# Reordering the long attention rows, the first rope moves and TensorE fillers in a macaron transformer block

### Which function is being tuned?

```python
x = x + 0.5 * ffn(layernorm(x))
x = x + attn(layernorm(x))
x = x + 0.5 * ffn(layernorm(x))

def attn(x):                     # 16 heads, 64 semantic + 64 rope features, values 128 wide
    scores = g * (qs @ ks.T) / 8 + (1 - g) * (rope(qg) @ rope(kg).T) / 8   # g = sigmoid(gate) per head
    return softmax(causal(scores)) @ v @ wo

def ffn(x):                      # top 2 of 16 routed experts (128 wide) and one shared expert (256 wide)
    out = sum over the two best e of combine[e] * (silu(x @ Wu[e]) * (x @ Wg[e])) @ Wd[e]
    return out + (silu(x @ Su) * (x @ Sg)) @ Sd
```

### What was edited?

Five things move. In the attention's second head, the S projections and G go one step earlier, VectorE takes the minima of rows 6 and 7 after the remainders of rows 4 and 5 and not before, in step (1, 5) its output add also comes after that row's remainder, ScalarE takes the next group's first exponential after row 6's copies, and its split of the V weights goes to the group's end. At the start of the attention, the first two rope halves are both moved before the barrier, VectorE takes one of the remainders, and some of the second half's work goes ahead of the barrier. After the barrier VectorE takes the first two minima between its remainders. In the FFN, one filler matmul comes before each later wait of the slot inversion, and six before the first down product. (Two mask semaphores become one; not shown.)

```diff
-BUSY_HEAD, BUSY_STATS, BUSY_ROUTE, BUSY_TAIL, BUSY_HALF = 14, 3, 7, 5, 12
+BUSY_HEAD, BUSY_STATS, BUSY_ROUTE, BUSY_TAIL, BUSY_HALF, BUSY_HIDDEN = 14, 3, 7, 5, 12, 6
...
+    def geo_low_signal(self, r, which):
+        if r == 0:
+            return (self.geo_los[0] if which else self.geo_first_low), 1
+        return self.geo_los[1], which + 1
...
     # sync, FFN, before the barrier
-                start.geo_move(sp, 0, 0)
+                for which in range(2):
+                    start.geo_move(sp, 0, which)
     # gpsimd, FFN
                 start.rope(pool, 0)
-                for which in range(2):
-                    start.geo_low(pool, 0, which)
+                start.geo_low(pool, 0, 1)
+                start.geo_low(pool, 1, 0)
     # scalar, FFN
+                start.geo_high(act, 0, 0)
                 start.sem_high(act, 1, 0, chunk_bank(("S", 1, 0)))
-                start.geo_high(act, 0, 0)
-                for which in range(2):
-                    start.geo_out(act, 1, which, chunk_bank(("X", 1, which)))
+                start.geo_out(act, 1, 0, chunk_bank(("X", 1, 0)))
                 start.geo_high(act, 0, 1)
+                start.geo_out(act, 1, 1, chunk_bank(("X", 1, 1)))
                 for is_k in range(2):
                     start.sem_high(act, is_k, 1, chunk_bank(("S", is_k, 1)))
+                start.geo_high(act, 1, 0)
     # vector, FFN
                     start.norm.low(dve, b)
+                start.geo_low(dve, 0, 0)
                 start.sem_low(dve, 1, 0, chunk_bank(("S", 1, 0)))
     # tensor, FFN
                         if t % 4 == 0:
+                            if k + t > 0:
+                                keep_busy(4, 1)
                             pe.wait_ge(hot_ready, 2 * k + t // 4 + 2)
...
             invert_slots()
+            keep_busy(4, BUSY_HIDDEN)
             project_down(0)
...
-    (1, 2): ([], [("W", 1, 0)]),
-    (1, 3): ([("S", 1, 0)], []),
-    (1, 4): ([("S", 1, 1)], [("G", 1)]),
+    (1, 2): ([("S", 1, 0)], [("W", 1, 0)]),
+    (1, 3): ([("S", 1, 1)], [("G", 1)]),
+    (1, 4): ([], []),
...
-LOWS_AT = dict(zip(STEPS, [0, 0, 0, 0, 0, 0, 0, 0,  1, 0, 0, 0, 0, 0, 1, 0]))
-EXPS_AT = dict(zip(STEPS, [3, 1, 1, 3, 2, 2, 2, 2,  1, 3, 3, 2, 3, 2, 0, 3]))
+LOWS_AT = dict(zip(STEPS, [0, 0, 0, 0, 0, 0, 0, 0,  1, 0, 0, 0, 2, 2, 1, 0]))
+EXPS_AT = dict(zip(STEPS, [3, 1, 1, 3, 2, 2, 2, 2,  1, 3, 3, 2, 3, 2, 2, 3]))
...
-O_SPLIT, W_SPLIT = (0, 3), (1, 4)
+ROWS_FIRST = ((1, 5),)
+
+O_SPLIT, W_SPLIT, V_SPLIT = (0, 3), (1, 4), (1, 7)
...
     # sync, attention
-            for r, which in ((0, 1), (1, 0), (1, 1)):
-                start.geo_move(sp, r, which)
+            for which in range(2):
+                start.geo_move(sp, 1, which)
     # gpsimd and scalar, attention
-            for which in range(2):
-                start.geo_low(pool, 1, which)
+            start.geo_low(pool, 1, 1)
-            for which in range(2):
-                start.geo_high(act, 1, which)
+            start.geo_high(act, 1, 1)
...
                         if (hh, i) == W_SPLIT and not last:
                             split(qk_loaded, g + 3, wqk_hi, wqk[:, HI, :], raw_qk[:],
                                   chunk_index(g, ("S", 1, 1), first, last) + 1)
+                        if (hh, i) == V_SPLIT and not last:
                             split(v_loaded, g + 2, wv_hi, wv[:, HI, :], raw_vo[:])
     # vector, attention
-            for is_k in range(2):
-                start.sem_low(dve, is_k, 1, start.places["S", is_k, 1])
+            start.sem_low(dve, 0, 1, start.places["S", 0, 1])
+            lows((0, 0, 0))
+            start.sem_low(dve, 1, 1, start.places["S", 1, 1])
+            lows((0, 0, 1))
...
-            for i in range(2):
-                lows((0, 0, i))
...
-                            elif part < 3:
+                            elif part == 2 and (hh, i) in ROWS_FIRST:
+                                beside(BESIDE[hh, i][0] + BESIDE[hh, i][1])
+                            elif part == 2 or part == 0 and (hh, i) not in ROWS_FIRST:
                                 beside(BESIDE[hh, i][part // 2])
```

More of the change, by code:

```diff
@@ L263, in __init__ @@
         self.gate_ready = a.sem("gate_ready")
-        self.mask_zero = a.sem("mask_zero")
-        self.mask_ready = a.sem("mask_ready")
+        self.mask_step = a.sem("mask_step")
+        self.geo_first_low = a.sem("geo_first_low")
         self.qk_loaded = a.sem("qk_loaded")
@@ L345, in geo_low @@
         engine.tensor_tensor(turned[:, 2 * which, :], turned[:, 2 * which, :], turned[:, 2 * which + 1, :], ALU.subtract)\
-              .then_inc(self.geo_los[r], 1)
+              .then_inc(self.geo_low_signal(r, which)[0], 1)
     def geo_move(self, sp, r, which):
         turned, _, _ = self.buffers(r)
-        sp.wait_ge(self.geo_los[r], which + 1)
+        sp.wait_ge(*self.geo_low_signal(r, which))
         move_blocks(sp, self.qk, turned, 0, r, which, self.geo_moved[r])
@@ L370, in mask_made @@
     def mask_made(self, pool):
-        pool.memset(self.mask[:], 0.0).then_inc(self.mask_zero, 1)
-        pool.wait_ge(self.mask_zero, 1)
+        pool.memset(self.mask[:], 0.0).then_inc(self.mask_step, 1)
+        pool.wait_ge(self.mask_step, 1)
         pool.affine_select(out=self.mask[:, N - P:N], in_=self.mask[:, N - P:N], compare_op=ALU.is_ge, fill=NEG,
-                           base=0, pattern=[[-1, P]], channel_multiplier=1).then_inc(self.mask_ready, 1)
+                           base=0, pattern=[[-1, P]], channel_multiplier=1).then_inc(self.mask_step, 1)
     def low_parts(self, pool):
```

### What does the profiler show before the change?

The page is one execution under the profiler, slowest core; times in us unless marked ns, Lnnn a source line. Parts: engine busy times, 40 slices in busy tenths (PEclk is TensorE's granted clock), DMA queues, the critical chain, the costliest instruction groups (busy, mean ns, idle before and its releaser), DMA issues. The chain is left out here.

```text
span 726.6 us, 11775 instructions
## 1 busy us (share of the span) xinstructions
PE 657.1 (90%) x3868; PEld 562.0 (77%) x3868; DVE 480.9 (66%) x1289; ACT 395.0 (54%) x884; POOL 290.7 (40%) x259
## 2 busy tenths in 40 slices
PE   8899977599899999999989999999998997989990
PEld 5678855488798889879879888987987987677870
DVE  6734469666857757767785775776778777854444
ACT  4345424575756747656575674765657554344430
POOL 1265356464354324326435433432643000066325
PEclk9789999799999999999999999999999999999995
DMA  8946541521403213032030321303113000956634
GB/s 296 345 126 148 117 149 48 123 65 32 103 1 73 50 53 72 1 102 56 19 102 2 73 53 49 74 1 102 43 32 73 1 1 28 318 189 175 128 95 144
DMA packets 36747, 66.50 MB, mean 92 GB/s; under 512 B 5904, under 2 KB 17040, under 8 KB 36560
## 3 DMA queue, kind: packets, MB, share of 16 engines
q1 hardware_dynamic: 32176, 53.42, 25.1%
q0 software_dynamic: 4512, 12.33, 7.7%
HBM read 37.68 MB, written 11.27 MB: 67 GB/s over the span
## 5 line engine op out<-in xcount | busy, mean ns | idle before, releaser
L1429 ACT ACTIVATE at_probs<-at_S,at_low 128x128 f32<-128x128 f32 (+7 forms) x128 | 95.3, 745 | 45.6 <-DVE at_low L1557 45.4
L1568 DVE TENSOR_TENSOR at_pt<-at_TR,at_pt 128x512 fp32r<-128x512 f32 (+1 forms) x192 | 100.5, 551 | 23.0 <-ACT at_pt L1438 20.7
L1557 DVE CUSTOM_DVE_ANT_0 at_S<-at_S,st_mask 128x128 f32<-128x128 f32 (+7 forms) x128 | 96.3, 752 | 6.1 <-PE at_S L1668 5.9
L1438 ACT ACTIVATE at_pt<-at_TR 128x512 fp32r<-128x512 f32 (+1 forms) x192 | 87.0, 490 | 22.8 <-PE at_TR L1699 22.2
L1699 PE MATMUL at_TR<-all_consts,at_probs 128*128 128x128 f32 x576 | 84.5, 274 | 13.5 <-DVE at_pt L1568 12.3
L603 POOL DMA_INDIRECT f_rows<-xn_dram,f_sources x62 | 59.6, 962 | 74.0 <-DVE f_sources L818 44.1
L1699 PEld LDWEIGHTS at_TR<-all_consts,at_probs 128*128 128x128 f32 x576 | 66.6, 140 | 23.1 <-issue 17.0
L212 POOL TENSOR_TENSOR st_rot<-st_rot,st_cs 128x512 f32<-128x512 f32 x15 | 19.4, 1290 | 156.1 <-ACT st_x L1452 151.7
L1666 PE MATMUL at_S<-all_qk 128*128 128x512 f32 (+1 forms) x192 | 72.9, 379 | 8.6 <-DVE at_v L1615 8.4
L1390 POOL TENSOR_TENSOR st_rot<-st_rot 128x512 f32<-128x512 f32 x28 | 35.6, 1292 | 80.2 <-ACT st_rot L1471 80.2
L1667 PE MATMUL at_S<-all_qk 128*128 128x512 f32 (+1 forms) x192 | 67.3, 350 | 0.0
(11 more groups left out here) (223 smaller groups left out, 1733.0 us busy)
## 6 DMA issues: line engine op xcount, KB each, us to landing
all_qk<-st_rot SPq DMA_DIRECT2D x120, 128.0 KB, 2.4
un_w_routed<-in_w_ffn SPq DMA_DIRECT2D x16, 768.0 KB, 11.5
y_dram<-f_rows SPq DMA_DIRECT2D x30, 256.0 KB, 2.5
st_raw_qk<-in_w_qk SPq DMA_DIRECT2D x9, 512.0 KB, 3.6
st_raw_vo<-in_w_v SPq DMA_DIRECT2D x8, 256.0 KB, 2.9
st_raw_vo<-in_w_o SPq DMA_DIRECT2D x8, 256.0 KB, 2.9
f_w_raw<-in_w_ffn SPq DMA_DIRECT2D x4, 384.0 KB, 4.1
xn_dram<-f_rows SPq DMA_DIRECT2D x3, 512.0 KB, 8.0
```

The source lines that it names most:

```text
L1429: act.activation(probs_of(i, n), scores_of(i, n), ACT.Exp, bias=low[:, i % 4:i % 4 + 1], scale=-1.0, accum_out=total[:, i % 4:i % 4 + 1]). ...
L1438: act.activation(pt_cells(HI, i // QT, kt0, n, i % QT), TR[:, (BATCH[i] + c) % 2, 0:n, :], ACT.Copy)\
L1557: dve.tensor_tensor_reduce(scores_of(i, n), scores_of(i, n), mask[:, N - n:N], 1.0, 3.0e38, ALU.add, ALU.min, low[:, i % 4:i % 4 + 1]).the ...
L1568: dve.tensor_tensor(pt_cells(LO, i // QT, kt0, n, i % QT), TR[:, (BATCH[i] + c) % 2, 0:n, :], pt_cells(HI, i // QT, kt0, n, i % QT).bitcas ...
```

### How long did it take before?

| what | value |
|---|---|
| median of 3 runs | 726.17 us |
| profiled execution: its time / span | 728.31 us / 726.6 us |
| TensorE (PE) busy | 657.1 us, 90% |
| VectorE (DVE) / ScalarE (ACT) / GpSimd (POOL) busy | 480.9 / 395.0 / 290.7 us |
| 190 to 580 us (attention): PE busy | 374.9 of 390 us, granted clock 1.00 |
| 130 to 140 us (around the barrier): PE busy, granted clock | 1.61 us, 0.71 |
| 30 to 40 us (first FFN): PE busy, granted clock | 8.00 us, 0.59 |

### What happened to the run time?

Run time went up by 6.7%.

The kernel became slower: 775.55 us median (772.25 to 778.94, 5 runs) against 726.23 us (725.83 to 727.82) for the kernel before in the same comparison, a ratio of 1.067 with a 95% interval of 1.063 to 1.071. The profiled execution has a span of 775.3 us. TensorE is busy for 678.0 us, 21 us more than before, although the change adds only 18 filler matmuls in the two FFNs.

What follows compares the result with a forecast made beforehand. The prediction took TensorE to bound the attention. From 726.2 us it added 16 for the attention's steps and took off 4 for the barrier and 3 for the fillers, giving 735 us, range 718 to 745.

Steps and rivals of the forecast that it cites:

- What bounds the attention: Attention, 190 to 580 us: TensorE busy 374.9 of 390 us; reordering removes at most about 2 us per group.
- The chain: Second head's long rows: row 7's minimum, exponential and add in series cost 3.2 us; net loss 2 to 2.5 us per group.
- The 1.6 us: Attention groups: ScalarE's later V split and earlier rope copy give back some 1.6 us of the serial work.
- The microsecond for the S projection: Attention groups: S one step earlier adds a remainder while VectorE waits for row 4's scores, costing about another microsecond.
- The barrier: Start of the attention: second half of the moves issued before the barrier lets first scores start some 4 us earlier.
- The fillers: FFNs: fillers cover the 1.58 us hole before the first down product; 1 to 2 us each, together about 3.
- The sum: Whole kernel: 726.2 + 16 - 4 - 3 = 735 us; chances 0.36 faster, 0.06 within 0.2%, 0.58 slower.
- the attention's steps: Attention's reordered steps: a loss of 2 to 2.5 us in each of seven groups, about +16 us.

### Why the forecast had the right sign and less than a fifth of the size

- **The cause.** The kernel lost 49 us, where the forecast had 9, because the new order strings VectorE's and ScalarE's work on the long rows (a row is 128 queries of one head) into one chain that TensorE has to wait for. With the minima of rows 6 and 7 and the output add put back in front of the remainders, and all else as changed, the kernel took 738.1 us in place of 775.6; with all of the attention's step order put back it took 733.3 us. In each of seven groups the output projection's wait for VectorE's remainder of the values' product had grown from 0.3 to 3.0 us.
- **What bounds the attention: right.** The forecast put the limit at TensorE, with two short stops per group (0.75 us before row 5's transposes and 1.08 us before row 7's) as all there was to win. Row 5's stop did vanish, but other stops of 1.34, 0.86, 0.5 and 2.95 us came up, where 2.2 us had stood before.
- **The chain: right mechanism, term mis-sized.** This is the main step that failed. The forecast saw that row 7's minimum, its exponential and the output add would come one after another ahead of the remainder that the output projection waits for. It put the loss at 2 to 2.5 us per group, with 1.6 us taken off for a lighter ScalarE and about one added for the earlier S projection. From the first to the eighth group's copy of the output weights a group took 66.2 us on average, and 60.2 us before: 6.0 us more. The 1.6 us were the first error: a lighter ScalarE gives nothing back when it waits for VectorE, and it stood idle for 1.85 us before row 6's exponential and 2.02 us before row 7's. The chain was also longer than the part counted: row 6's minimum, too, comes behind row 4's remainder, and row 5's copies come behind row 6's exponential, so that row 5's remainder waits 1.27 us for them. The microsecond for the S projection was too much: with the minima and the add put back and the S projections still early, a group took 0.3 us more than with the whole old order. The Trainium skill, TensorE: Matmul & The Clock Gate, section "Architectural detail: the array is 16× 32×32, not 1× 128×128", says that VectorE's and ScalarE's queues are strictly first in, first out. The trace agrees: scores that had long been ready were taken up only behind the remainder (row 7's minimum at 330.47 us, with its scores ended by 325.9 us).
- **What was left out: the clock.** The forecast took TensorE's matmuls as fixed. After the 2.95 us stop the trace shows 0.41 us for a matmul of 256 columns that takes 0.28 us at full clock, and a granted clock of 0.50 (1.2 of 2.4 GHz) from 335.0 to 337.5 us. With the wait filled by repeated matmuls the clock stayed at 1.00 and the kernel took 766.7 us, some 9 us less. So about 9 of the 42 us in the attention are the clock's. The Trainium skill, TensorE: Matmul & The Clock Gate, section "What's actually happening", says that the throttled state is the default and that activity releases it; the filled wait, with its clock of 1.00, agrees. The clock is the smaller part: with it held, a group still took 64.5 us, 4.3 us more than before, and the kernel still lay above the forecast range's end of 745 us.
- **The barrier: wrong.** The forecast let the first scores start 4 us earlier because the second half of the moves (DMA copies of the rope halves) was issued ahead of the barrier. Two steps failed. The change also put one more GpSimd remainder ahead of the barrier, and the barrier opened about 4.2 us after GpSimd's last instruction ended: 131.4 to 135.6 us before, 135.2 to 139.4 us after. With that remainder and the ScalarE copy that it reads back behind it, it opened at 134.6 us, and the kernel (with the old step order) took 728.5 and not 733.3 us. And even then nothing was won on the kernel before (727.8 us beside it), although the first scores started 5.2 us earlier: the third row of scores waits for VectorE's remainders of the values, which end at 139.6 us in that run and ended at 139.9 us before.
- **The fillers: right about the clock, wrong about the time.** The first FFN's granted clock from 30 to 40 us rose from 0.59 to 1.00 (0.83 to 1.00 in the five kernels with the fillers), as hoped. But GpSimd's first gather of sources to its first gather of results took 65.6 us before and 64.4 to 65.4 us in these five, and the second FFN's first to last gather 82.1 us against 81.9 to 82.8 us. The 3 us forecast did not come. In this stretch GpSimd's first gathers run one every 1.25 us in both kernels; whether it is they that eat the gain was not tried.
- **The sum.** The forecast had +16 us for the attention's steps, -4 for the barrier and -3 for the fillers. Measured are about +42 for the attention's steps, +5 for the late GpSimd work at the barrier, and nothing that can be told from zero for the rest. The sign was right because the attention's loss, though put far too low, outweighed two gains that did not come.

### What carries over to other kernels?

Before work is moved behind another task on an in-order engine, follow the chain across both engines to the instruction the bottleneck engine waits for, and count every link: relief on one engine is worth nothing while it waits for the other. A stop of the matmul engine of some microseconds has a second price, the slower clock behind it, so a reordering that adds stops should be costed with both. Work moved ahead of a barrier is free only on an engine that the barrier doesn't wait for.

### What was not expected of the hardware?

- The barrier between the phases opened 4.2 us after the end of GpSimd's last instruction in all six kernels (131.4 to 135.6 us before, 135.2 to 139.4 us after, 130.4 to 134.6 us with GpSimd's part put back), while VectorE's last instruction ended 1.0 us, 5.9 us and 0.4 us ahead of the opening in these three. What GpSimd does in that time, the traces don't show.
- Behind a stop of 2.95 us, with shorter stops ahead of it (1.34 and 0.86 us in one of the groups), the clock fell to half in each of seven groups, in three of them only after the first matmuls behind the stop had run at full clock. The time at half clock differed from group to group: 2.3 us behind the stop that ended at 334.62 us, about 6 us behind the equal one that ended at 201.86 us. The times of the changed kernel spread over 6.7 us, those of the kernel with the wait filled over 1.1 us.
